# Reordering the start of the second attention while the first one ends

### Which function is being tuned?

```python
gates = jax.nn.softmax(x @ wg_w, axis=-1)
_, idx = jax.lax.top_k(gates, ROUTED)
...
q = _layernorm(q, q_norm_w, q_norm_b)
k = _layernorm(k, k_norm_w, k_norm_b)
attn = jax.nn.softmax(jnp.einsum('bhqd,bhkd->bhqk', q * scale, k), axis=-1)
o = jnp.einsum('bhqk,bhkd->bhqd', attn, v)
...
o = (masked_gates[..., None] * o).reshape(B, N, H * HD)
return o @ proj_w + proj_b
```

### What was edited?

On VectorE the gates of group 0 are put ahead of the sum of group 1's first squares. On ScalarE the second roots of group 0 and the exponential of the gates each move one step later, and the first roots of group 1 with the norm's root move behind the q and k copies of group 0. On TensorE the first two chunks of group 2 are projected ahead of group 0's transposes, in place of inside the loop's first pass. No work is added or left out.

```diff
@@ vector, begin_beside @@
             yield
-            squares_sum(1, 0)
             for part in range(self.gate_parts):
                 gates(0, part)
+            squares_sum(1, 0)
             yield
@@ scalar, begin_beside @@
             copy_chunk(1, 0)
             copy_chunk(1, 1)
+            yield
             roots(0, 1)
-            yield
             copy_chunk(1, 2)
             copy_chunk(1, 3)
+            yield
             gate_exp(0)
-            yield
             copy_chunk(1, 4)
             copy_chunk(1, 5)
+            yield
+            for u in range(4):
+                copy_qk(0, u)
             roots(1, 0)
             norm_root(5)
-            yield
-            for u in range(4):
-                copy_qk(0, u)
             yield
@@ tensor, ahead of the transposes @@
+        if kind != "B":
+
+            project(2, 0)
+            project(2, 1)
         for u in range(self.qk_uses):
             turn_qk(0, u)
             yield
@@ tensor, the loop @@
-            if chunks:
+            if chunks and g:
                 project(g + 2, 0)
...
             if chunks:
-                project(g + 2, 1)
+                if g:
+                    project(g + 2, 1)
                 project(g + 2, 2)
```

More of the change, by code:

```diff
@@ L1346, in begin_beside @@
             copy_chunk(1, 1)
+            yield
             roots(0, 1)
-            yield
             copy_chunk(1, 2)
             copy_chunk(1, 3)
+            yield
             gate_exp(0)
-            yield
             copy_chunk(1, 4)
             copy_chunk(1, 5)
-            roots(1, 0)
-            norm_root(5)
             yield
@@ L1359, in begin_beside @@
                 copy_qk(0, u)
+            roots(1, 0)
+            norm_root(5)
             yield
```

### What did one profiled run look like?

How to read it: one execution, slowest core, us unless ns; L and a number is a source line. 1 busy time by engine, 2 the same in 40 slices (tenths; PEclk the granted TensorE clock), 3 DMA queues, 4 the chain that set the end, 5 groups by cost and what they waited for, 6 DMA issues and landing times.

```text
span 1231.3 us, 26757 instructions
## 1 busy us (share of the span) xinstructions
PE 1153.6 (94%) x8874; PEld 999.3 (81%) x8874; DVE 931.5 (76%) x2392; ACT 869.1 (71%) x3173; POOL 455.1 (37%) x479
## 2 busy tenths in 40 slices
PE   6998788988899999999999999999988998999998
PEld 3996566767788888888888888888876777799998
DVE  5568998896799999999877778788763788555433
ACT  2676878976788888888888888888874643544432
POOL 0001021123243434333433444444461500999854
PEclk9999989999899999999999999999998999999999
DMA  9402002000000000000030000000004542556200
GB/s 374 157 1 79 1 2 78 2 1 2 2 2 2 2 2 2 2 1 2 2 81 2 2 2 2 1 2 1 2 23 160 196 180 104 159 163 180 82 10 16
DMA packets 30356, 64.04 MB, mean 52 GB/s; under 512 B 4622, under 2 KB 26878, under 8 KB 28926
## 3 DMA queue, kind: packets, MB, share of 16 engines
q1 hardware_dynamic: 30220, 62.32, 15.3%
HBM read 43.73 MB, written 18.58 MB: 51 GB/s over the span
## 4 chain that ended last, share of the span: by engine, by line
PE 62%; DVE 19%; ACT 14%; issue 4%; DMA 0%; POOL 0%; SPq 0%; DVEq 0%; POOLq 0%; ACTq 0%
ACT t_p L1283 7%; PE bank L1609 6%; PE bank L381 5%; DVE f_eq L2065 4%; PE bank L1583 4%; PE bank L1531 4%; PE bank L1574 3%; PE bank L1600 3%; PE bank L1551 3%; PE bank L1535 3%; PE bank L1534 3%; PE bank L1532 3%; PE bank L1533 3%; PE bank L2174 2%; PE bank L2170 2%
## 5 line engine op out<-in xcount | busy, mean ns | idle before, releaser
L1283 ACT ACTIVATE t_p<-bank,t_nmax 108x108 f32<-108x108 f32 x792 | 270.4, 367 | 38.0 <-DVE t_nmax L784 36.7
L1111 POOL TENSOR_TENSOR t_sq<-t_raw 108x768 f32<-108x768 f32 x88 | 154.4, 1754 | 137.7 <-ACT t_raw L1231 136.8
L2299 POOL TENSOR_TENSOR f_hid_lo<-f_hid,f_hid_hi 128x432 fp32r<-128x432 f32 (+2 forms) x144 | 143.1, 1021 | 99.4 <-ACT f_hid_hi L2285 98.8
L1283 ACT ACTIVATION_READ_ACCUMULATOR t_p<-bank,t_nmax 108x1 f32 x792 | 175.1, 221 | 0.0
L784 DVE TENSOR_REDUCE t_nmax<-bank 108x2 f32<-108x216 f32 (+1 forms) x242 | 121.6, 518 | 45.8 <-PE bank L1574 27.9
L801 DVE TENSOR_TENSOR t_p<-t_p,t_rinv 108x432 f32<-108x432 f32 x198 | 143.8, 726 | 6.8
L2285 ACT CAST f_hid_hi<-f_hid 128x432 fp32r<-128x432 f32 (+2 forms) x144 | 73.1, 514 | 99.9 <-DVE f_hid L2256 55.2
L1583 PE MATMUL bank<-ident,t_p 108*108 108x108 f32 x792 | 109.7, 261 | 23.6 <-ACT t_pT L1291 21.5
L1583 PEld LDWEIGHTS bank<-ident,t_p 108*108 108x108 f32 x792 | 81.5, 133 | 55.8 <-ACT t_pT L1291 34.8
L1291 ACT COPY t_pT<-bank 108x432 f32<-108x432 f32 x198 | 106.6, 539 | 25.0 <-PE bank L1583 25.0
L1119 POOL TENSOR_TENSOR t_xl<-t_xt,t_xh 128x108 fp32r<-128x108 f32 x44 | 18.9, 429 | 237.9 <-DVE t_xh L752 237.9
(11 more groups left out here) (229 smaller groups left out, 3315.4 us busy)
## 6 DMA issues: line engine op xcount, KB each, us to landing
spilled<-f_slot SPq DMA_DIRECT2D x76, 216.0 KB, 1.9
f_slot<-spilled SPq DMA_DIRECT2D x76, 216.0 KB, 2.7
A_x<-in_x SPq DMA_DIRECT2D x5, 1728.0 KB, 18.7
A_w<-in_tok_w SPq DMA_DIRECT2D x5, 768.0 KB, 7.2
f_raw_down<-in_w_proj SPq DMA_DIRECT2D x1, 2304.0 KB, 11.2
out_tokens<-h SPq DMA_DIRECT2D x21, 81.0 KB
f_raw<-in_w_mfc SPq DMA_DIRECT2D x3, 512.0 KB, 4.7
f_raw<-in_w_mfc SPq DMA_DIRECT2D x6, 256.0 KB, 6.3
```

The lines of the kernel that those rows point to most:

```text
L1111: pool.tensor_tensor(sq, v, v, ALU.mult).then_inc(s["sq"], 1)
L1283: act.activation(b.p[g % 2][:, m, :], self.scores_of(g, m), ACT.Exp, bias=b.nmax[:, m:m + 1], accum_out=b.rsum[:, m:m + 1]).then_inc(s["ex ...
L2299: pool.tensor_tensor(self.hid_lo[m % 4][:, c], self.hid[m % 4][:, c], self.hid_hi[m % 4][:, c].bitcast(F32), ALU.subtract).then_inc(s["lo" ...
```

### What were the times without the change?

| what | value |
|---|---|
| median of 3 runs | 1233.2 us (1230.91 to 1233.72) |
| the profiled execution's own time | 1233.1 us |
| its span | 1231.3 us |
| TensorE busy | 1153.6 us (94%) |
| VectorE busy | 931.5 us (76%) |
| ScalarE busy | 869.1 us (71%) |
| GpSimd busy | 455.1 us (37%) |

### What happened to the run time?

Change in run time: -0.32%.

Median 1229.06 us (1225.33 to 1230.62, 10 runs) against 1232.31 us for the kernel before, run beside it (1230.53 to 1235.13, 10 runs): ratio 0.9968, 95% interval 0.9959 to 0.9977. The medians differ by 3.25 us; the ratio, which is taken over all runs, makes it 3.9 us, with an interval from 2.8 to 5.1 us. The forecast was 1229.5 us, between 1226.8 and 1232.4. The profiled execution took 1230.62 us, its span is 1228.8 us. It is the slowest of the ten.

What follows compares the result with a forecast made beforehand. The prediction took a chain of waits over three in-order queues, not any engine's total work, as the bound. Gains of 2.7 and about 1.1 us were taken as 3.7: 1233.2 - 3.7 = 1229.5 us, range 1226.8 to 1232.4.

Steps and rivals of the forecast that it cites:

- the terms given for it, 2.7 and 1.1: Last values starting at about 305.0 gain 2.7 us; the output projection keeping its fast rate gains about 1.1 us more.
- the first maximum: VectorE, second attention: roots behind the q and k copies hold back scaling and sum; start near 315.0 instead of 318.76.
- The chain at the gates: VectorE to ScalarE to TensorE: first four gate operations end near 304.2, last values start at about 305.0; 2.7 us gained.
- The slow rate of TensorE: After 2.74 us idle, the output projection takes 2.25 us against 1.14 just before; keeping the fast rate gains about 1.1 us.
- The projections ahead of the transposes: TensorE: one of two stood before the scores anyway; the other adds about 0.9 us, roughly repaid by faster transposes and scores.
- The way to the other side: Wait moves behind first scores, TensorE idles, slow rate hits first full group; loses some 4 us: 1235.8 us; slower 0.06.

### Why was the prediction right, and where its sum was not?

The main cause: two instructions of ScalarE's queue, ahead of the copy of the first attention's last output, hung on one late sum of VectorE, and the change frees the copy from both. One was the exponential of the gates, which waited 3.66 us, because VectorE had a sum of squares ahead of the gates and that sum waited for GpSimd. The other was the roots of group 1's first half, which need that same sum: in the kernel before it was done by the time ScalarE came to them, but with the gates put ahead of it they wait for it. With the gates put first and these roots put behind the copies of q and k, nothing else changed, the kernel took 1227.91 us against 1231.89 for the kernel before (ratio 0.9964, 95% interval 0.9952 to 0.9976); the whole change has 0.9968. With the gates first and the roots left where they were it took 1232.4 us against 1232.28 (1.0006, 0.9996 to 1.0016): the roots then waited 4.07 us and the output's copy started 1.2 us later than before. With all of ScalarE's moves and the sum left ahead of the gates it took 1230.12 us against 1232.28 (0.9991, 0.9981 to 1.0): the exponential still waited 3.24 us. In the traces, one of each kernel, counted from a bias addition of GpSimd ahead of the change to the same addition three groups later, VectorE's move alone gains 0.29 us, ScalarE's alone 2.84 us, both together 6.04 us; some 2.9 us come only with both.

- **The time.** 1229.5 us was forecast and 1229.06 measured; the gain was to be 3.7 us (the terms given for it, 2.7 and 1.1, add up to 3.8) and was 3.25 between the medians, 3.48 in the trace. It was kept to within a microsecond, as forecast: the last of the 44 bias additions comes at 896.53 us in place of 898.98, which is 2.92 us earlier by the same count. That the sum came out so near is in part luck. The trace after is 0.47 us late ahead of the change; with that taken off it is 4.36 us ahead of the trace before at the end of the output projection and 4.28 us at the first maximum, more than the 3.7 us forecast, and then loses 0.8 us that the sum had put at nothing.
- **The chain at the gates: right.** The four gate operations were to end near 304.2 and ended at 304.33; the last values were to start at about 305.0 and started at 305.41 (303.86 and 304.94 on the clock of the trace before). That is where the sum took its 2.7 us; it was 2.80.
- **What that step left out: the roots.** The sum credited the 2.7 us to the freed exponential and copy of the probabilities, and spoke of the roots' move only as something that holds VectorE back. But the 2.7 us are lost without that move. With gates and exponential moved and the roots left, the last values started at 305.34 and the kernel still took 1232.67 us against 1231.89 (1.0007, 0.9995 to 1.0018). The step that is missing is following ScalarE's queue past the first wait: the roots further down in it wait for the sum that has just been delayed. The Trainium skill, PSUM — Partial Sum Buffer, section "Engine vs sequencer instructions", calls ScalarE's and VectorE's queues strictly first in, first out; by that rule the later wait blocks the copy behind it, and the trace agrees with its 4.07 us.
- **The slow rate of TensorE: right for the output projection, and more than that.** The output projection was to be 1.1 us shorter if TensorE did not idle for 2.74 us ahead of the last values; it took 1.23 us in place of 2.25. The granted clock between 305 and 312 us went from 0.69 to 1.00, of the two levels 1.2 and 2.4 GHz the full one throughout. The values ahead of it (0.76 us in place of 1.31) gained as well, and so did the transposes and scores behind it: with VectorE's and ScalarE's parts alone the trace is 4.35 us ahead at the end of the output projection and 6.03 us at the first maximum.
- **The projections ahead of the transposes: priced too low, by the traces.** One of the two was said to stand between the transposes and the scores anyway, and the other to cost about 0.9 us that faster transposes and scores repay. With VectorE's and ScalarE's parts and TensorE's queue left alone the trace gains 6.04 us against 3.48 with the whole change; that kernel took 1226.55 us against 1232.28 (0.9959, 0.9942 to 0.9976), and the interval overlaps that of the whole change, so the run times do not show the difference by themselves. The 2.56 us are read from one trace of each, in two parts. Up to the first maximum it is 1.75 us: that starts at 312.65 in place of 314.95, less the 0.55 us by which the two executions differ ahead of the change. The scores themselves start only 1.1 us later (312.93 against 311.25, less 0.55), near the 0.9 us of the forecast. But the maximum stands in VectorE's queue behind a scaling that needs the roots, the roots stand behind the q and k copies, and these behind the transposes, which both chunks delay: the scaling starts at 312.75 in place of 310.44, which is 1.76 us later with the same taken off. This is the step of the sum that failed: the price was taken at the scores, and the first maximum hangs on the roots. The faster transposes and scores are there, but they come from the other two parts and would be there without the chunks. The other 0.8 us come in the first full group: the two chunks are missing behind the scores, TensorE idles 2.17 us there in place of 0.66, and its granted clock from 319 to 332 us is 0.75 in place of 1.00; that this rate is what cost the 0.8 us is read from the trace and was not tried by itself, and whether it falls in every execution is not known. With TensorE's part alone the kernel took 1232.21 us against 1232.28 (1.0008, 0.9997 to 1.0019): there the chunks delay the transposes too, and TensorE's earlier return to its full rate repays them (granted clock 0.83 from 312 to 319 us, in place of 0.58).
- **The way to the other side happened in part.** It was said that the wait might move behind the first scores, TensorE idle there and its slow rate fall into the first full group, at a loss of some 4 us and 1235.8 us in all. All three are in the trace; the loss was 0.8 us. The 1235.8 us do not come out of that sum: 1229.5 and 4 make 1233.5.
- **The first maximum.** Forecast near 315.0, measured 314.95, or 314.48 on the clock of the trace before. That step was worked out with the roots late, which is what happened: the scaling waited 2.42 us for them and the maximum stood behind it in VectorE's queue. Two errors left little mark on the time of the whole. The unseen need for the roots' move concerns which part earns the gain, and the whole change contains that move. The too small price of the projections met a gain from the full rate that was also taken too small.

Left open: whether the projections ahead could be placed so that they neither delay the transposes nor leave a gap was not tried.

### What carries over to other kernels?

When a wait is taken out of an in-order queue, go on down that queue to the next instruction that waits, and check that what it needs was not delayed by the same edit: here one of two moves alone gave 0.3 us in the trace and the other 2.8 us, and both together 6.0 us. Work pulled forward into an engine's queue is no filler if it stands ahead of a short chain that other engines wait for, and it leaves a hole where it was taken from: here the traces put 1.75 us on the first and 0.8 us on the second. To tell which part of a reordering earns its gain, run the parts: the whole change was faster than before, but its trace gains 3.5 us where two of its three parts gain 6.0. The run times, with intervals of some 2 to 4 us, could not have told these two apart; a mark ahead of the change in each trace did.

### What was not expected of the hardware?

TensorE lost its full rate soon after an idle time of only 2.17 us. In the trace after, the chunk that follows at once still ran at the full rate (matmuls of 0.34 us from 317.71), and from about 319 to 325 us they took about one and a half times to twice as long. In the run with VectorE's and ScalarE's parts, with 0.66 us of idle time at that place, the granted clock stayed at 1.00. Each is one trace, and no run changed this gap alone.

A copy of two elements in each partition on VectorE (L899) took 1.30 us at 306.12, against 0.16 us in the steady part of the same trace (at 319.52). It ended at 307.42; GpSimd's squares ran from 305.94 to 307.40, as GpSimd's timeline of the kernel after shows:

```profile
304.31 1.47 POOL L1111 TENSOR_TENSOR t_sq<-t_raw 108x768 f32<-108x768 f32 x1 [0.17 <-POOL t_xh L1122]
...
305.94 1.46 POOL L1111 TENSOR_TENSOR t_sq<-t_raw 108x768 f32<-108x768 f32 x1
```

An earlier operation of the gates (L891, at 305.15) shows the same: it took 0.66 us, against 0.23 in the trace before, and ended at 305.81, where the squares from 304.31 ended at 305.78. In the rows this stands as a longer instruction and not as a wait.

The Trainium skill, SBUF — State Buffer, section "SBUF: two separate sides", says that GpSimd and VectorE's instructions of certain kinds share one pair of ports under an exclusive lock, which the one that starts first holds for its whole instruction; the trace agrees, in that the copy started 0.18 us behind the squares and ended 0.02 us behind them. It did not lie on the chain of the whole change, where the roots came long after the sum had ended. But the gates moved ahead of the sum now meet more of the squares, and took 5.4 us in place of 4.0 (303.77 to 309.22, against 306.20 to 310.23 before).
